# A decoder layer on eight cores: one down product moved behind the last gate products, the last output in halves, one ternary pass moved, and the first value product moved ahead of the scoring

## The chip, the cores and the metric

The kernel runs on the 8 cores of one Trainium2 chip, two dies of four cores. Every core computes one of the 8 sequences of the batch and no core talks to another. A core has five engines with a queue of instructions each: TensorE (PE, matrix products into PSUM), VectorE (DVE), ScalarE (ACT), GpSimd (POOL), and SyncE (SP), which here only starts transfers. The metric is the device time in microseconds (us) of the slowest core. The kernel before has a median of 331.5 us over 3 runs, from 329.52 to 331.63.

## The reference

The input x is (8, 512, 512), the context (8, 64, 512). Three blocks follow each other, each on the layer norm of x and added back to it:

```python
x = x + attn(layernorm(x))      # 16 heads of 32, 8 key heads, rope, causal softmax, @ wo
x = x + xattn(layernorm(x))     # low-rank queries and keys, 64 context rows, masked softmax, @ W_o
x = x + ffn(layernorm(x))       # below

def h_bitlinear(x, w):          # Hadamard rotation, 8-bit activations, ternary weights
    return act_quant(fwht(x)) @ weight_quant(w).T
ffn = h_bitlinear(silu(h_bitlinear(x, w_gate)) * h_bitlinear(x, w_up), w_down)
# act_quant: q = round(x * 127 / max|row|); weight_quant: clip(round(w / mean|w|), -1, 1) * mean|w|
```

The parts below concern the self attention's scores and values, the second half of the cross attention, and the end of the feed forward block.

## The kernel before, in words

All work is written out by hand: each engine has one program, the order in it is fixed, and semaphores hold an engine until another one has come so far. 512 rows of x are four tiles of 128 rows (t = 0 to 3).

**Scoring (lines 751 to 776 of the PE program).** For the row maxima of the self attention the PE computes 32 jobs `scores_for_max(n)` of two 128x512 products (L503) into three pairs of PSUM banks in turn, and DVE takes the maximum of each (`maximum(n)`, L1243). A job can only start when DVE is done with the job three before it. Behind each job stands one filler out of the table `BESIDE`: half a value product `values(t)` (L493, two of four chunks; all four fill PSUM bank t % 2, which ACT copies to `vw`), products for the cross attention, or a `warm_up` product of ones that nobody reads (L398). Ahead of job 0 the PE runs ten such warm-up products while the rotated queries and keys are stacked by transfers. Job 22 is followed by `values_to_outputs` (L474), which needs the bank that `maxima_to_rows(0)` wrote and ACT read.

**Cross attention.** For each half of the rows the PE makes rotary queries (`rope_queries`, L591, eight products in four banks) and DVE multiplies them with the two tables (`rotate_queries`, L1300 and L1301). The PE then scores tile t (`cross_scores`), DVE masks and centres (`mask_and_centre`, L1329, L1332, L1334), ACT takes the exponential (`cross_exp`, L950), DVE sums (`denominators`, L1339, L1341), POOL normalises (`normalise`, L1714), the PE transposes (`cross_transposes`, L638), ACT copies out (`cross_evacuate`, L957) and DVE takes the low part (`cross_low`, L1318). Between these steps DVE makes the weights of the up product ternary in four quarters (`ternary(1, quarter)`, L1211). Each quarter frees a quarter of the buffer `wst`; SP waits for it and loads a quarter of the down weights there, which ACT sums in `magnitudes(2, quarter)` (L909). `magnitudes(2, 2)` stands in ACT's queue directly ahead of `cross_evacuate(0)`.

**Feed forward.** Sixteen groups n (four tiles t, four groups g of 512 columns) go through the PE: `ffn_gate_up(t, (g,))` (L689, gate bank then up bank), and two groups later `ffn_hidden_rotate` (L701). Groups 1 and 3 share the gate bank 3 and the up bank 4. DVE scales the gate (`scaled_gate`, L1379), ACT takes silu (L991), DVE multiplies with the up bank (`hidden`, L1390). For each tile DVE and POOL do the rest of the Hadamard rotation: `pair` (L1399, L1400) after two rotated groups, `butterfly` on POOL (L1734, L1735), `sums_across` and `differences_across` on DVE (L1419, L1423), then two maxima (`ffn_maximum2`, L1429) and five small operations (`ffn_scales2`). ACT rounds to integers (L1005, L1014), the PE transposes them (L713), ACT copies them to `f2qT` (L1021), and `ffn_down(t)` (L726) multiplies with the down weights. `ffn_out(t)` on DVE (L1465) scales and adds, and SP stores the tile. For the last tile DVE does one half of the rotation itself (`high_half`, L1411, L1412), since POOL works on the other.

```python
                if t == NT - 1 and g == 2:
                    ffn_down(0)
```

This puts the down product of tile 0 between the groups (3, 2) and (3, 3) of the PE's queue.

Of the kernel before, what the change touches and what calls it, by code (L numbers as in the profile page):

```python
# [12 lines left out]
P = 128  # L13
# [5 lines left out]
ALU = mybir.AluOpType  # L19
# [4 lines left out]
S, D = 512, 512  # L24
NT, KC = S // P, D // P
# [5 lines left out]
FC, FG = F // P, F // 512  # L31
# [15 lines left out]
BESIDE = [("values", 0, 0), ("values", 0, 1), ("values", 1, 0), ("values", 1, 1),  # L47
# [3 lines left out]
          ("values", 2, 0), ("values", 2, 1), ("values", 3, 0), ("values", 3, 1),  # L51
# [25 lines left out]
DOWN_BANK = [0, 7, 0, 7]  # L77

# [15 lines left out]
def block_kernel(nc, x, seg, ctxT, wq, wk, wv, wo, wkvc, wdq, wuqT, wqr, wuk, wkr2, wkrs2, wuv, wox,  # L94
                 gateT, upT, downT, had, rope_self, rope_cross, krope, iota, ident, out):
    ctx = ExitStack()
    with ctx:
# [161 lines left out]

        def wait_for(engine, name, count):  # L260
            engine.wait_ge(sems[name], count)

        @block.sync
        def _(sp):
# [100 lines left out]
            for t in range(NT):  # L365
                sp.wait_ge(sems["y"], t + 1)
                sp.dma_start(out[t * P:(t + 1) * P, :], xcur[:, t, :]).then_inc(sems["store"], 16)
            sp.wait_ge(sems["store"], 16 * NT)

        @block.tensor  # L370
        def _(pe):

            reader = {}
# [344 lines left out]
            def ffn_down(t):  # L718
                if t == 0:
                    pe.wait_ge(sems["downed"], 4)  # L720
                take(DOWN_BANK[t])
                for half in range(2):
                    wait_for(pe, *transposed_ready(t, half))
                    for c in range(8):
                        k = 8 * half + c
                        mm = pe.matmul(ps[:, DOWN_BANK[t], :], f2qT[:, k, :], down_w[:, k, :], start=k == 0, stop=k == FC - 1)  # L726
                mm.then_inc(sems["down_ps"], 1)
                reader[DOWN_BANK[t]] = ("y", t + 1)

# [21 lines left out]
            warm_up(10, 6)  # L751
# [98 lines left out]
            for n in range(FG * NT + 2):  # L850
# [13 lines left out]
                if t == NT - 1 and g == 2:  # L864
                    ffn_down(0)
# [9 lines left out]
        def _(act):  # L875
# [164 lines left out]
            high_parts(2)  # L1040
            for n in range(32):
# [113 lines left out]
        def _(dve):  # L1155
# [307 lines left out]
            def ffn_out(t):  # L1463
                dve.wait_ge(sems["down_ps"], t + 1)
                dve.scalar_tensor_tensor(xcur[:, t, :], ps[:, DOWN_BANK[t], :], f2s[:, t, 5:6], xcur[:, t, :],  # L1465
                                         ALU.mult, ALU.add).then_inc(sems["y"], 1)
# [57 lines left out]
            ternary(1, 2)  # L1524
            rotate_queries(1)
            denominators(0)
            mask_and_centre(1)
# [58 lines left out]
            ffn_out(0)  # L1586
            pair(NT - 1, 1)
            ffn_maximum2(2, 1)
            ffn_scales2(2)
            high_half(NT - 1)  # L1590
# [220 lines left out]
```

## Time and profile before

| | us |
|---|---|
| median of 3 runs | 331.5 |
| profiled execution, its own time | 330.97 |
| its span, first to last instruction of the slowest core (core 3) | 329.0 |
| spans of the 8 cores | 326.1 to 329.0 |
| busy PE / DVE / ACT / POOL | 306.7 / 248.0 / 165.4 / 127.0 |

The profile shows one execution, on the slowest of its cores. All times in it count from the first instruction of that core. A busy PE is not a PE at its peak: a matmul record covers its pipeline, and records of a run overlap, so starts are compared with starts. The granted clock is the share of full TensorE speed that the chip gave: 1.00 is 2.4 GHz, 0.50 is 1.2 GHz, and 0.81 is a level between them that all cores show in the first half.

### The profile page before, as it was taken

To read this page: it belongs to the slowest core of one execution; us is meant where nothing else is said; L and a number is where in the kernel's file an instruction comes from. 1 tells how busy PE (TensorE), PEld (TensorE's weight loads), DVE (VectorE), ACT (ScalarE), POOL (GpSimd) and SP (SyncE) were. 2 spreads that over 40 slices of the span, in tenths; PEclk is the share of its full clock that TensorE was granted. 3 is DMA by queue.
4 is the path that set the end of the run, shared out by engine and by line. 5 is a ranking of instruction groups with operands and counts; after the bars stand their busy time and mean duration, and the time that the engine had idled before them with its cause. 6 is when DMAs were issued, how large, how long until landed. Compare 5 with 4: busy or idle time off the path is not lost.

```text
span 329.0 us, 5136 instructions; the slowest of 8 cores (326.1 to 329.0 us)
## 1 busy us (share of the span) xinstructions
PE 306.7 (93%) x2028; PEld 227.1 (69%) x2028; DVE 248.0 (75%) x345; ACT 165.4 (50%) x207; POOL 127.0 (39%) x107
## 2 busy tenths in 40 slices
PE   5999999999999999799999979998999999797875
PEld 5888988885433333134499979987879999795642
DVE  2588678878844989845546999897977679997993
ACT  1441211212489758688546550453466734657461
POOL 2368200001037838201615894405100666593500
PEclk9698888888888888578888997999999999999799
DMA  6987999999953016547000163030000000000002
GB/s 180 297 287 117 193 210 132 136 336 310 345 177 101 0 67 180 203 128 253 2 2 2 47 209 129 0 129 0 0 3 2 2 1 2 2 2 0 34 0 96
DMA packets 14023, 35.49 MB, mean 108 GB/s; under 512 B 1744, under 2 KB 2384, under 8 KB 12720
## 3 DMA queue, kind: packets, MB, share of 16 engines
q1 hardware_dynamic: 13344, 34.05, 38.4%
q0 software_dynamic: 656, 1.11, 1.3%
q8 instruction: 16, 0.26, 0.3%
q14 instruction: 7, 0.06, 0.1%
HBM read 29.07 MB, written 1.05 MB: 92 GB/s over the span
## 4 chain that ended last, share of the span: by engine, by line
PE 72%; DVE 16%; issue 5%; ACT 3%; DMA 1%; POOL 0%; SPq 0%; DVEq 0%; ACTq 0%
PE ps L689 7%; PE ps L503 5%; PE ps L560 5%; PE ps L521 5%; PE ps L534 5%; PE ps L591 4%; PE ps L701 4%; PE ps L474 3%; PE ps L584 3%; PE ps L586 3%; PE ps L585 3%; PE ps L576 3%; PE ps L493 3%; PE ps L448 2%; PE ps L406 2%
## 5 line engine op out<-in xcount | busy, mean ns | idle before, releaser
L1243 DVE TENSOR_REDUCE negmax<-ps 128x2 f32<-128x1024 f32 x32 | 38.5, 1222 | 8.5 <-PE ps L503 8.5
L944 ACT ACTIVATE pt<-ps 128x1024 f32<-128x1024 f32 x32 | 31.2, 1023 | 11.1 <-PE ps L521 11.0
L521 PEld LDWEIGHTS ps<-qs,ks 98*128 98x128 f32 x64 | 12.7, 227 | 20.6 <-ACT pt L944 14.3
L503 PE MATMUL ps<-ks,qs 96*128 96x512 f32 x64 | 26.6, 501 | 0.0
L521 PE MATMUL ps<-qs,ks 98*128 98x512 f32 x64 | 23.3, 485 | 1.7 <-ACT pt L944 0.9
L1675 POOL TENSOR_TENSOR psum<-pt,pt 128x1024 f32<-128x1024 f32 x4 | 10.1, 2534 | 28.6 <-ACT pt L944 14.6
L701 PE MATMUL ps<-had_sb,hid 128*128 128x128 f32 x128 | 18.7, 292 | 2.5 <-DVE hid L1390 2.5
L534 PE MATMUL ps<-pt,vw 128*32 128x512 f32 x128 | 20.8, 729 | 0.0
L991 ACT ACTIVATE sgate<-sg 128x512 f32<-128x512 f32 x16 | 10.1, 629 | 20.3 <-DVE sg L1379 20.2
L1287 DVE RECIPROCAL rcp<-ps 128x512 f32<-128x512 f32 x4 | 13.4, 3356 | 8.3 <-issue 5.4
L1681 POOL DMA_DIRECT2D qs<-rows x4 | 2.4, 594 | 44.8 <-ACT rows L935 44.8
L1697 POOL TENSOR_TENSOR vp_lo<-vp,vp_hi 128x512 fp32r<-128x512 f32 x8 | 17.1, 2176 | 4.4 <-ACT vp_hi L1096 4.4
L1734 POOL TENSOR_TENSOR hy<-hx 128x512 f32<-128x512 f32 x7 | 8.9, 1271 | 25.2 <-DVE hx L1400 25.2
L689 PE MATMUL ps<-fqT,up_w 128*128 128x128 bf16 x256 | 16.9, 219 | 1.8 <-DVE hid L1390 1.8
L701 PEld LDWEIGHTS ps<-had_sb,hid 128*128 128x128 f32 x128 | 16.4, 200 | 2.9 <-DVE hx L1400 2.6
L689 PE MATMUL ps<-fqT,gate_w 128*128 128x128 bf16 x256 | 16.9, 219 | 0.8 <-ACT fqT L982 0.8
L1615 POOL TENSOR_SCALAR vare<-mv 128x1 f32<-128x1 f32 x12 | 3.7, 312 | 35.5 <-DVE mv L1169 35.5
L560 PE MATMUL ps<-wo_sb,aT 128*128 128x512 f32 x32 | 17.1, 703 | 0.0
L689 PEld LDWEIGHTS ps<-fqT,gate_w 128*128 128x128 fp8e4 x256 | 15.2, 98 | 2.1 <-ACT fqT L982 1.0
L1714 POOL TENSOR_TENSOR ex<-ex,xrec 128x1024 f32<-128x1024 f32 x4 | 9.5, 2393 | 18.1 <-DVE xrec L1341 18.1
L689 PEld LDWEIGHTS ps<-fqT,up_w 128*128 128x128 fp8e4 x256 | 14.9, 98 | 2.1 <-DVE hid L1390 2.1
L726 PE MATMUL ps<-down_w,f2qT 128*128 128x512 fp8e4 x64 | 14.5, 379 | 1.3 <-ACT f2qT L1021 1.1
(201 smaller groups left out, 842.7 us busy)
## 6 DMA issues: line engine op xcount, KB each, us to landing
wox_sb<-in_wox SPq DMA_DIRECT2D x8, 512.0 KB, 12.5
wst<-in_gateT SPq DMA_DIRECT2D x4, 1024.0 KB, 11.5
wst<-in_upT SPq DMA_DIRECT2D x4, 1024.0 KB, 6.3
wst<-in_downT SPq DMA_DIRECT2D x4, 1024.0 KB, 6.2
qs<-parts SPq DMA_DIRECT2D x24, 128.0 KB, 10.7
wuqT_sb<-in_wuqT SPq DMA_DIRECT2D x2, 768.0 KB, 11.3
ks<-parts SPq DMA_DIRECT2D x12, 128.0 KB, 8.7
xcur<-in_x SPq DMA_DIRECT2D x4, 256.0 KB, 4.9
```

The lines of the kernel that those rows point to most:

```text
L503: mm = pe.matmul(ps[:, b0 + u, :], qs[0:96, h + u, t * P:(t + 1) * P], ks[0:96, h // 2, :], start=True, stop=True)
L521: mm = pe.matmul(ps[:, b0 + u, :], ks[0:98, pair, kt * P:(kt + 1) * P], qs[0:98, 2 * pair + u, :], start=True, stop=True)
L534: mm = pe.matmul(ps[HD * strip:HD * (strip + 1), b, :], vw[:, kt, g * HD:(g + 1) * HD], pt[(8 * c + 2 * kt + strip // 2) % 8][:, 512 * (st ...
L560: mm = pe.matmul(ps[:, t + 2, :], aT[:, c, t * P:(t + 1) * P], wo_sb[:, c, :], start=c == 0, stop=c == KC - 1)
L591: mm = pe.matmul(to, a, b, start=n == 0, stop=stop and n == len(pairs) - 1)
L689: mm = pe.matmul(ps[:, b, u * P:(u + 1) * P], w[:, c, f:f + P], fqT[:, t % 2, c, :], start=c == 0, stop=c == KC - 1)
L701: mm = pe.matmul(ps[:, b, u * P:(u + 1) * P], hid[t % 2][:, 4 * g + u, :], had_sb[:, 0, 0:P].bitcast(F32), start=True, stop=True)
L726: mm = pe.matmul(ps[:, DOWN_BANK[t], :], f2qT[:, k, :], down_w[:, k, :], start=k == 0, stop=k == FC - 1)
L944: act.activation(pt[j % 8][:, :], ps[:, b0:b0 + 2, :].rearrange("p b q -> p (b q)"), ACT.Exp, scale=SELF_SCALE).then_inc(sems["probs"], 1)
L1243: dve.tensor_reduce(negmax[:, t, h:h + 2], ps[:, b0:b0 + 2, :], AX.X, ALU.max, negate=True).then_inc(sems["smax"], 1)
L1287: step(dve.reciprocal(rcp[:, :], ps[:, b + 1, :]))
L1697: pool.tensor_tensor(to, whole, hi.bitcast(F32), ALU.subtract).then_inc(sems[name + "_lo"], 1)
```

## The change

Five edits, which touch the queues of PE, DVE, ACT and SP:

1. `values(0)` stands ahead of the scoring, in place of eight of the ten warm-up products, and ACT copies it out ahead of its own loop. The fillers in `BESIDE` move up: jobs 0 to 3 have `values(1)` and `values(2)`, jobs 16 and 17 `values(3)`, and jobs 18 and 19 a warm-up product each.
2. `ternary(1, 2)` stands behind `denominators(0)` instead of ahead of `rotate_queries(1)`.
3. `ffn_down(0)` stands behind the rotation of group (3, 2), ahead of that of group (3, 3).
4. On DVE `ffn_out(0)` and the last `pair` stand behind the second maximum and the scales of tile 2.
5. The last down product is made in two halves of 256 columns, 32 matmuls instead of 16, the second half in bank 1; output, addition and store of that tile are in halves too.

The end of the PE's queue, around `ffn_down(0)` (`hid1_168` is the hidden tile of t = 3, `f2q` the integers), before:

```order
L689 MATMUL ps<-fqT_164,up_w_93 128x128 x16
L701 MATMUL ps<-had_sb_56,hid1_168 128x128 x4
L726 MATMUL ps<-down_w_57,f2qT_175 128x512 x16
L689 MATMUL ps<-fqT_164,gate_w_92 128x128 x16
L689 MATMUL ps<-fqT_164,up_w_93 128x128 x16
L701 MATMUL ps<-had_sb_56,hid1_168 128x128 x12
L713 MATMUL ps<-ident_b_61,f2q_174 128x128 x16
```

and changed:

```order
L695 MATMUL ps<-fqT_164,up_w_93 128x128 x16
L707 MATMUL ps<-had_sb_56,hid1_168 128x128 x4
L695 MATMUL ps<-fqT_164,gate_w_92 128x128 x16
L695 MATMUL ps<-fqT_164,up_w_93 128x128 x16
L707 MATMUL ps<-had_sb_56,hid1_168 128x128 x8
L735 MATMUL ps<-down_w_57,f2qT_175 128x512 x16
L707 MATMUL ps<-had_sb_56,hid1_168 128x128 x4
L719 MATMUL ps<-ident_b_61,f2q_174 128x128 x16
```

The 16 down matmuls moved past the last gate and up group and past two of the three rotations that followed.

DVE's queue behind the last `hidden`, up to the first operation of `high_half` (`hy_171` is tile 2, `hx_170` tile 3), before:

```order
L1390 TENSOR_TENSOR hid_168<-sgate,ps 128x512
L1429 TENSOR_REDUCE f2s<-hy_171 128x1
L1465 SCALAR_TENSOR_TENSOR xcur<-ps,f2s,xcur 128x512
L1399 TENSOR_TENSOR hx_170<-hx_170,ps 128x512
L1400 TENSOR_TENSOR hx_170<-hx_170,ps 128x512
L1429 TENSOR_REDUCE f2s<-hy_171 128x1
L1435 TENSOR_SCALAR f2s<-f2s,fs 128x1
...
L1442 TENSOR_SCALAR f2s<-f2s,fs 128x1
L1411 TENSOR_TENSOR hy_172<-hx_170 128x4x128
```

and changed:

```order
L1402 TENSOR_TENSOR hid_168<-sgate,ps 128x512
L1441 TENSOR_REDUCE f2s<-hy_171 128x1 x2
L1447 TENSOR_SCALAR f2s<-f2s,fs 128x1
...
L1454 TENSOR_SCALAR f2s<-f2s,fs 128x1
L1411 TENSOR_TENSOR hx_170<-hx_170,ps 128x512
L1412 TENSOR_TENSOR hx_170<-hx_170,ps 128x512
L1479 SCALAR_TENSOR_TENSOR xcur<-ps,f2s,xcur 128x512
L1423 TENSOR_TENSOR hy_172<-hx_170 128x4x128
```

The same operations stand there; the pair and the output of tile 0 moved behind the maxima and scales of tile 2.

DVE's queue in the cross attention, from the end of `mask_and_centre(0)`, before:

```order
L1334 TENSOR_TENSOR ex<-ex,xmax 128x1024
L1211 SCALAR_TENSOR_TENSOR up_w<-wst,wthr,up_w 128x2048
L1300 TENSOR_TENSOR xc<-ps,ropex_sb 128x256
...
L1301 TENSOR_TENSOR xs<-ps,ropex_sb 128x256
L1339 TENSOR_REDUCE xsum<-ex 128x16
L1341 RECIPROCAL xrec<-xsum 128x16
L1329 TENSOR_TENSOR ex<-ps,maskt 128x1024
```

and changed:

```order
L1346 TENSOR_TENSOR ex<-ex,xmax 128x1024
L1312 TENSOR_TENSOR xc<-ps,ropex_sb 128x256
...
L1313 TENSOR_TENSOR xs<-ps,ropex_sb 128x256
L1351 TENSOR_REDUCE xsum<-ex 128x16
L1353 RECIPROCAL xrec<-xsum 128x16
L1223 SCALAR_TENSOR_TENSOR up_w<-wst,wthr,up_w 128x2048
L1341 TENSOR_TENSOR ex<-ps,maskt 128x1024
```

The ternary pass moved past the sixteen rotations and the sums of tile 0.

The diff:

```diff
-BESIDE = [("values", 0, 0), ("values", 0, 1), ("values", 1, 0), ("values", 1, 1),
+BESIDE = [("values", 1, 0), ("values", 1, 1), ("values", 2, 0), ("values", 2, 1),
...
-          ("values", 2, 0), ("values", 2, 1), ("values", 3, 0), ("values", 3, 1),
+          ("values", 3, 0), ("values", 3, 1), ("warm", 0), ("warm", 0),
...
+LAST_BANK = 1
...
+        def output_parts(t):
+
+            return (slice(0, D // 2), slice(D // 2, D)) if t == NT - 1 else (slice(0, D),)
...
             for t in range(NT):
-                sp.wait_ge(sems["y"], t + 1)
-                sp.dma_start(out[t * P:(t + 1) * P, :], xcur[:, t, :]).then_inc(sems["store"], 16)
-            sp.wait_ge(sems["store"], 16 * NT)
+                for part, cols in enumerate(output_parts(t)):
+                    sp.wait_ge(sems["y"], t + part + 1)
+                    sp.dma_start(out[t * P:(t + 1) * P, cols], xcur[:, t, cols]).then_inc(sems["store"], 16)
+            sp.wait_ge(sems["store"], 16 * (NT + 1))
...
             def ffn_down(t):
                 if t == 0:
                     pe.wait_ge(sems["downed"], 4)
-                take(DOWN_BANK[t])
-                for half in range(2):
-                    wait_for(pe, *transposed_ready(t, half))
-                    for c in range(8):
-                        k = 8 * half + c
-                        mm = pe.matmul(ps[:, DOWN_BANK[t], :], f2qT[:, k, :], down_w[:, k, :], start=k == 0, stop=k == FC - 1)
-                mm.then_inc(sems["down_ps"], 1)
-                reader[DOWN_BANK[t]] = ("y", t + 1)
+                for part, cols in enumerate(output_parts(t)):
+                    b = LAST_BANK if part else DOWN_BANK[t]
+                    take(b)
+                    for half in range(2):
+                        if cols.start == 0:
+                            wait_for(pe, *transposed_ready(t, half))
+                        for c in range(8):
+                            k = 8 * half + c
+                            mm = pe.matmul(ps[:, b, cols], f2qT[:, k, :], down_w[:, k, cols], start=k == 0,
+                                           stop=k == FC - 1)
+                    mm.then_inc(sems["down_ps"], 1)
+                    reader[b] = ("y", t + part + 1)
...
                 by_heads(wuk_sb, "kT", half, half)
-            warm_up(10, 6)
+            values(0)
+            warm_up(2, 6)
...
-                if t == NT - 1 and g == 2:
+                if n == FG * NT:
                     ffn_down(0)
...
             high_parts(2)
+            values(0)
             for n in range(32):
...
             def ffn_out(t):
-                dve.wait_ge(sems["down_ps"], t + 1)
-                dve.scalar_tensor_tensor(xcur[:, t, :], ps[:, DOWN_BANK[t], :], f2s[:, t, 5:6], xcur[:, t, :],
-                                         ALU.mult, ALU.add).then_inc(sems["y"], 1)
+                for part, cols in enumerate(output_parts(t)):
+                    dve.wait_ge(sems["down_ps"], t + part + 1)
+                    b = LAST_BANK if part else DOWN_BANK[t]
+                    dve.scalar_tensor_tensor(xcur[:, t, cols], ps[:, b, cols], f2s[:, t, 5:6], xcur[:, t, cols],
+                                             ALU.mult, ALU.add).then_inc(sems["y"], 1)
...
             mask_and_centre(0)
-            ternary(1, 2)
             rotate_queries(1)
             denominators(0)
+            ternary(1, 2)
             mask_and_centre(1)
...
             ffn_maximum2(2, 0)
-            ffn_out(0)
-            pair(NT - 1, 1)
             ffn_maximum2(2, 1)
             ffn_scales2(2)
+            pair(NT - 1, 1)
+            ffn_out(0)
             high_half(NT - 1)
```

## Rows read from the trace of the kernel before

**Rows 1.** The page: span, and granted clock in 40 slices (digits are tenths).
```profile
span 329.0 us, 5136 instructions; the slowest of 8 cores (326.1 to 329.0 us)
PEclk9698888888888888578888997999999999999799
```

**Rows 2.** Spans of all cores and their mean granted clock.
```profile
core 3: 329.0 us, clock 0.880
core 6: 328.9 us, clock 0.893
```

**Rows 3.** Timeline of PE, scoring: start, us, line, operation xcount [idle before, releaser].
```profile
76.14 1.28 PE L474 MATMUL ps<-wox_sb,vT 128*64 128x512 f32 x4 [0.23 <-ACT rows L935]
```

**Rows 4.** Timeline of DVE, scoring: the maxima of jobs 19 to 24.
```profile
72.53 1.22 DVE L1243 TENSOR_REDUCE negmax<-ps 128x2 f32<-128x1024 f32 x1 [0.35 <-PE ps L503]
74.10 3.49 DVE L1243 TENSOR_REDUCE negmax<-ps 128x2 f32<-128x1024 f32 x3 [0.35 <-PE ps L503]
78.20 2.36 DVE L1243 TENSOR_REDUCE negmax<-ps 128x2 f32<-128x1024 f32 x2 [0.61 <-PE ps L503]
```

**Rows 5.** Timeline of DVE and POOL, cross attention.
```profile
193.19 3.39 DVE L1211 SCALAR_TENSOR_TENSOR up_w<-wst,wthr,up_w 128x2048 fp8e4<-128x2048 f32 x1
196.50 0.41 DVE L1300 TENSOR_TENSOR xc<-ps,ropex_sb 128x256 f32<-128x256 f32 x1
...
203.21 1.16 DVE L1329 TENSOR_TENSOR ex<-ps,maskt 128x1024 f32<-128x1024 f32 x1
...
209.43 2.26 DVE L1211 SCALAR_TENSOR_TENSOR up_w<-wst,wthr,up_w 128x2048 fp8e4<-128x2048 f32 x1
...
209.60 3.86 POOL L1714 TENSOR_TENSOR ex<-ex,xrec 128x1024 f32<-128x1024 f32 x1 [4.32 <-DVE xrec L1341]
```

**Rows 6.** Timeline of PE and ACT, cross attention, core 3.
```profile
197.29 0.39 PE L591 MATMUL ps<-qc,wqr_hi 128*128 128x256 f32 x1 [1.81 <-DVE xs L1301]
...
207.88 1.90 ACT L909 ACTIVATE down_w<-wst 128x2048 fp8e4<-128x2048 f32 x1
```

**Rows 7.** One stretch of core 3: PE busy, granted clock, DMA share, GB/s.
```profile
199.00:202.20 3.20, 3.20 (x14) 0.50 0.89 323
```

**Rows 8.** Timeline of PE on core 6, second cross transposes.
```profile
214.55 1.09 PE L638 MATMUL ps<-ident_f,ex 128*128 128x128 f32 x8 [0.63 <-POOL ex L1714]
```

**Rows 9.** The page's DMA issues: KB each, median us to landing.
```profile
wst<-in_gateT SPq DMA_DIRECT2D x4, 1024.0 KB, 11.5
...
wst<-in_downT SPq DMA_DIRECT2D x4, 1024.0 KB, 6.2
...
out<-xcur SPq DMA_DIRECT2D x4, 256.0 KB, 2.0
```

**Rows 10.** Timeline of PE, POOL and ACT, end of the feed forward.
```profile
294.72 3.62 PE L726 MATMUL ps<-down_w,f2qT 128*128 128x512 fp8e4 x16
...
304.76 2.05 PE L701 MATMUL ps<-had_sb,hid 128*128 128x128 f32 x8 [2.46 <-DVE hid L1390]
...
322.11 3.61 PE L726 MATMUL ps<-down_w,f2qT 128*128 128x512 fp8e4 x16 [0.19 <-DVE f2qT L1460]
...
297.42 1.27 POOL L1735 TENSOR_TENSOR hx<-hy 128x512 f32<-128x512 f32 x1
...
296.89 2.17 ACT L1005 ACTIVATE fv<-hy,f2s 128x1024 f32<-128x1024 f32 x2
```

**Rows 11.** Timeline of DVE, end of the feed forward.
```profile
299.26 0.69 DVE L1379 TENSOR_TENSOR sg<-ps,gsc 128x512 f32<-128x512 f32 x1 [2.35 <-PE ps L689]
...
300.47 1.22 DVE L1419 TENSOR_TENSOR hy<-hx 128x1024 f32<-128x1024 f32 x1
...
306.92 0.69 DVE L1399 TENSOR_TENSOR hx<-hx,ps 128x512 f32<-128x512 f32 x1 [0.51 <-PE ps L701]
...
310.30 0.68 DVE L1411 TENSOR_TENSOR hy<-hx 128x512 f32<-128x512 f32 x1
...
325.76 0.75 DVE L1465 SCALAR_TENSOR_TENSOR xcur<-ps,f2s,xcur 128x512 f32<-128x512 f32 x1 [3.14 <-PE ps L726]
```

## The prediction

> **What bounds the kernel now.** I read the page first, then the spans of the cores, then the timelines of the stretches that the change touches, and asked in each which wait ends last. The span is 329.0 us on core 3, with core 6 at 328.9 [rows 1, 2]; the execution's own time, 330.97, lies 1.97 above it. So two cores set the end, and a term counts with what it gives on the worse of the two.
>
> In the scoring the pace is set by two engines in turn. Where a job's filler is half a value product, DVE starts a maximum every 1.57 us (72.53 to 74.10) and stands idle for 0.35 of it, held by PE; where the filler is short, three maxima take 3.49, which is 1.16 each, and DVE is the bound [rows 4]. Before job 23 DVE waits 0.61 for PE, which was held in its turn by the four `L474` products at 76.14, and those by ACT's copy of the maxima [rows 3, 4].
>
> In the cross attention DVE is late: PE waits 1.81 for the rotated queries, which stand behind a ternary pass of 3.39 [rows 5, 6]. Behind that gap core 3 shows 1.2 GHz (0.50) for 3.20 us [rows 7].
>
> At the end DVE is the path. It waits 2.35 for the gate products of group (3, 3), because a down product stands in front of them on PE, and its sums start at 300.47; it reaches `high_half` at 310.30, and from there to the end, 18.7 us, one chain of DVE, PE, DVE and a store runs [rows 10, 11].
>
> **The change part by part.**
>
> *Value product ahead of the scoring.* Eight 128-wide warm-ups become four 256-wide products: the same columns, so job 0 starts when it did. ACT's copy comes in a time when ACT waits for PE. Jobs 0 to 17 keep a filler of the same length. Jobs 18 and 19 lose theirs, so two starts of DVE move from 1.57 to 1.16 apart: 2 x 0.41 = 0.82. PE, freed of two halves, reaches `L474` more than 0.82 earlier, so the 0.61 before job 23 goes too. Sum 1.43. Ends: 0.82 (the 0.61 stays, since ACT's copy is then late) and 1.6 (the idle times plus the 0.08 by which records that follow each other overlap, per job). I take 1.45, near the upper end, because PE's lead is larger than the wait. The stages behind are chains of PE, ACT and DVE that start from here; the loads that they need move earlier too, since SP waits for the fourth value product, which now comes two jobs sooner.
>
> *Ternary pass moved.* DVE ends its centring at 193.2, and the first product to rotate is just finished. Rotations and sums last from 196.50 to 203.21, 6.71 us [rows 5]; so DVE is done at about 200.4, and the ternary pass follows. It took 3.39 with POOL's low parts beside it and 2.26 later [rows 5]; by 200.4 the low parts are over, so I take 2.26 and `mask_and_centre(1)` starts at 202.7 instead of 203.21: 0.5 earlier. With 3.39 it would be 0.6 later; those are the ends for DVE.
>
> PE gains more, since its wait of 1.81 goes and, on core 3, the slow stretch behind it. But it can't keep that. The second cross transposes need POOL's second normalisation, which ends at 209.60 + 3.86 = 213.46 [rows 5]; on core 6, which had no slow stretch, PE already waited 0.63 for it [rows 8]. That normalisation follows DVE, so it moves by 0.5. On core 6 the term is 0.5. On core 3 it is 0.5 plus what PE was late beyond the normalisation, some 0.6 of the 1.6 that half speed cost in 3.20 us: 1.1.
>
> The pass also frees a buffer. The third quarter of the down weights is loaded from 202.7 on instead of 196.6. Landing took 6.2 in the median [rows 9], so 208.9, and ACT's sum of it, at 207.88 before [rows 6], starts 1.0 later, with the copy of the first transposes behind it. DVE needs that copy at 211.1 (209.43 + 2.26 less 0.5), and it now ends at 208.9 + 1.9 + 1.0 = 211.8. The low part of it then ends as late as before, but PE's second transposes, at 213.0, still find it ready. So the 0.5 stands with nothing left beside it.
>
> *Down product moved.* DVE is free at 296.91 (299.26 less 2.35). The gate products of (3, 3) start at 294.72 now, where the down product stood, and are done before that. Gate scaling and `hidden` take 1.21 (299.26 to 300.47), to 298.1; the sums then wait for POOL, which ends at 298.69 [rows 10, 11]. They start at 298.75 instead of 300.47: 1.72. What follows on DVE up to `high_half` is the same work in another order: 9.83 before, with 0.51 of waiting for the last rotation, which ran at half speed behind an idle PE on core 3 [rows 10, 11]. Two dependent maxima now follow each other directly, some 0.15 more. So 1.5 on a core without the 0.51, and 2.1 on core 3.
>
> What is late next: the last rotation now stands behind the down product. The rotation before it waits for ACT's copy of a bank, and ACT has 2.17 of rounding from 296.89, then a silu and that copy, to about 300.1 [rows 10]. Then a rotation of 1.0 (half of the 2.05 that eight took), the down product of 3.6 and a rotation of 1.0 [rows 10]: 305.7. DVE wants it at 306.3, behind the maxima and scales. The slack is 0.6. The down product's output on DVE has no reader but a store.
>
> *Last output in halves.* The last matmul ends where it did, if 32 of 256 columns take what 16 of 512 do (3.61, rows 10). DVE then adds 256 columns: 0.41 for such an operation against 0.75 [rows 5, 11], 0.34 less. I take 0.1 off for the doubled matmuls, whose price no row of this kind shows: between nothing and all of the 0.34. The store lands in 2.0 for 256 KB [rows 9]; for half of it I count no gain, with 0.5 as the upper end. Sum 0.25.
>
> **The sum.** Core 6: 1.45 + 0.5 + 1.5 + 0.25 = 3.7, so 325.2. Core 3: 1.45 + 1.1 + 2.1 + 0.25 = 4.9, so 324.1. The slower sets the span; plus 1.97 the forecast is **327.2 us**. That is 3.8 below the profiled execution's 330.97, which itself lies 0.5 below the median of 331.5.
>
> **The rivals.**
>
> *A load takes the wait's place.* If the third quarter of the down weights lands later than 6.4 us after its start, every us more holds ACT, the copy, DVE's low part and PE's second transposes. The gate quarters took 11.5 [rows 9], but with other loads in flight; here the queue has nothing else until the fourth quarter. Two us late gives 327.2 + 2.0 = 329.2. Chance 0.12.
>
> *The slack of 0.6 fails.* PE stands idle twice between 295.6 and 300.2 (for the up bank, then for ACT's copy). Rows 7 show half speed behind a gap of 1.81, and not on core 6 after the same gap. At 1.2 GHz for 3.2 us the last rotation ends 1.6 later, 1.0 behind DVE's need: 328.2, and a little more if the last down product is hit. Chance 0.15.
>
> *The scoring's gain is lost in the next stage*, if that starts on a transfer or another engine: 327.2 + 1.45 = 328.6. Nothing I read shows such a wait. Chance 0.13.
>
> *The clock stays lower for longer: slower than before.* All through the first half the granted clock is 0.81, and from about 182 us on it is 1.00 but for single dips [rows 1]. A PE without its gaps could bring 0.81 back over the second half. At 0.81 PE work takes 1.23 times as long; it decides from 16 us of bound work on (3.7 / 0.23), and over 30 us costs 6.9, so 334. Against it: PE was busy in nine tenths of the slices after 200 us at 1.00 already. The Trainium skill (TensorE: Matmul & The Clock Gate, Seeing it yourself) says that the chip takes a whole die to 13/16 once three cores run dense matmuls, for as long as the load lasts; the 0.81 of the first half agrees, the 1.00 under an equally busy PE later does not. Chance 0.05.
>
> **How the numbers follow.** The forecast has 0.55, with its own range from 326 to 328.3. The rest is above. The range from 325.0 to 330.2 takes in the upper ends of the terms and all rivals but the last; I leave 0.08 out at either end. About 1% is what a measurement of this kernel tells from no change: 328.2. Faster by over 1%: 0.51 of the forecast, 0.07 of the failed slack, 0.05 of the rest, 0.63. Slower by over 1%: 0.04. Within 1%: 0.33.
>
> **What would show it.** In the changed profile: the scoring's last maximum 1.4 earlier after the same job 0; no PE wait on DVE's rotations, and the second cross transposes still held by POOL; ACT's third sum of down weights ended by a transfer; DVE's wait for the last gate gone and one on POOL before the sums; no wait for the last rotation; `high_half` to end 18.4 instead of 18.7. The prediction is wrong if the first two gains show at their places and not at the first gate product, or if DVE waits for PE at the last pair.

## The result, and the profile after

The changed kernel has a median of 325.79 us over 6 runs (325.14 to 327.48), the kernel before 330.57 over 6. The ratio is 0.9865, with a 95% interval from 0.9818 to 0.9912. So the change is a gain of 1.35%, clear of the measurement. The forecast was 327.2, which is 1.4 above the measured time; the measured time lies inside the range that was named. The ratios here and below leave disturbed runs out.

The page of the changed kernel, and the spans of some cores (the execution took 325.35):

```profile
span 323.2 us, 5146 instructions; the slowest of 8 cores (305.4 to 323.2 us)
PEclk9988888888768888578888999999999999999999
...
core 0: 305.4 us, clock 0.989
core 2: 323.2 us, clock 0.894
core 3: 320.8 us, clock 0.901
core 6: 322.0 us, clock 0.901
```

Against [rows 1] the second half shows no dip any more. Cores 0 and 1 ran the first half at full clock (more on that at the end); the comparison below is with cores 2 to 7, which had 0.81 there, as all cores had before. Core 2 is the slowest.

DVE in the scoring, core 2, the maxima of jobs 4, 5, 17 and from 18 on, to be held against [rows 4]:

```profile
46.20 1.23 DVE L1255 TENSOR_REDUCE negmax<-ps 128x2 f32<-128x1024 f32 x1 [0.35 <-PE ps L509]
48.09 1.22 DVE L1255 TENSOR_REDUCE negmax<-ps 128x2 f32<-128x1024 f32 x1 [0.66 <-PE ps L509]
...
67.00 1.22 DVE L1255 TENSOR_REDUCE negmax<-ps 128x2 f32<-128x1024 f32 x1 [0.78 <-PE ps L509]
68.58 8.04 DVE L1255 TENSOR_REDUCE negmax<-ps 128x2 f32<-128x1024 f32 x7 [0.35 <-PE ps L509]
77.01 5.89 DVE L1255 TENSOR_REDUCE negmax<-ps 128x2 f32<-128x1024 f32 x5 [0.39 <-PE ps L509]
```

The seven maxima without a pause are what the change was to bring. New are the two idle times of 0.66 and 0.78. Before, the maxima of jobs 5 and 17 waited 0.37 and 0.35 (core 3):

```profile
50.89 1.23 DVE L1243 TENSOR_REDUCE negmax<-ps 128x2 f32<-128x1024 f32 x1 [0.37 <-PE ps L503]
...
69.38 1.22 DVE L1243 TENSOR_REDUCE negmax<-ps 128x2 f32<-128x1024 f32 x1 [0.35 <-PE ps L503]
```

ACT and PE of the changed kernel at the same two places, core 2. Each time PE's filler starts some 0.15 behind the end of ACT's copy (46.05 and 64.98):

```profile
45.68 0.37 ACT L940 COPY vw<-ps 128x256 f32<-128x256 f32 x1 [2.78 <-PE ps L499]
...
64.40 0.58 ACT L890 COPY vT<-ps 128x512 f32<-128x512 f32 x1 [2.61 <-PE ps L454]
...
46.19 1.26 PE L467 MATMUL ps<-kT,wuqT_sb 128*128 128x64 f32 x8
...
65.13 1.31 PE L499 MATMUL ps<-wv_sb,xT 128*128 128x256 f32 x4 [0.17 <-ACT vT L890]
```

DVE, PE, ACT and POOL in the cross attention, core 2:

```profile
191.69 0.42 DVE L1312 TENSOR_TENSOR xc<-ps,ropex_sb 128x256 f32<-128x256 f32 x1 [0.35 <-PE ps L597]
...
198.41 2.26 DVE L1223 SCALAR_TENSOR_TENSOR up_w<-wst,wthr,up_w 128x2048 fp8e4<-128x2048 f32 x1
200.59 1.22 DVE L1341 TENSOR_TENSOR ex<-ps,maskt 128x1024 f32<-128x1024 f32 x1
...
205.44 1.22 DVE L1351 TENSOR_REDUCE xsum<-ex 128x16 f32<-128x1024 f32 x1 [1.12 <-ACT ex L961]
...
210.94 1.09 PE L644 MATMUL ps<-ident_f,ex 128*128 128x128 f32 x8 [1.48 <-POOL ex L1728]
...
205.74 1.91 ACT L920 ACTIVATE down_w<-wst 128x2048 fp8e4<-128x2048 f32 x1 [0.33 <-DMA wst<-in_downT]
...
198.57 3.86 POOL L1728 TENSOR_TENSOR ex<-ex,xrec 128x1024 f32<-128x1024 f32 x1 [3.56 <-DVE xrec L1353]
207.03 3.86 POOL L1728 TENSOR_TENSOR ex<-ex,xrec 128x1024 f32<-128x1024 f32 x1 [4.60 <-DVE xrec L1353]
```

The wait of PE for DVE's rotations [rows 6] is gone, and the second cross transposes still wait for POOL, as they did on core 6 [rows 8].

The end of the feed forward, DVE and PE of core 2, against [rows 10, 11]:

```profile
295.63 1.22 DVE L1431 TENSOR_TENSOR hy<-hx 128x1024 f32<-128x1024 f32 x1 [0.62 <-POOL hx L1749]
...
303.21 0.68 DVE L1411 TENSOR_TENSOR hx<-hx,ps 128x512 f32<-128x512 f32 x1
...
304.40 0.75 DVE L1479 SCALAR_TENSOR_TENSOR xcur<-ps,f2s,xcur 128x512 f32<-128x512 f32 x1
305.06 0.68 DVE L1423 TENSOR_TENSOR hy<-hx 128x512 f32<-128x512 f32 x1
...
320.61 0.48 DVE L1479 SCALAR_TENSOR_TENSOR xcur<-ps,f2s,xcur 128x256 f32<-128x256 f32 x1 [1.26 <-PE ps L735]
...
293.87 1.07 PE L695 MATMUL ps<-fqT,up_w 128*128 128x128 bf16 x16 [1.20 <-DVE hid L1402]
...
297.01 1.16 PE L707 MATMUL ps<-had_sb,hid 128*128 128x128 f32 x8 [1.12 <-ACT hx L1009]
298.00 3.62 PE L735 MATMUL ps<-down_w,f2qT 128*128 128x512 fp8e4 x16
301.45 1.05 PE L707 MATMUL ps<-had_sb,hid 128*128 128x128 f32 x8
...
316.86 3.71 PE L735 MATMUL ps<-down_w,f2qT 128*128 128x256 fp8e4 x32 [0.19 <-DVE f2qT L1472]
```

Starts of named instructions, taken core by core from the timelines, give the stretches. Where two values are divided by a stroke, the lower is that of cores with no half clock in the stretch:

| stretch, us | before | after, cores 2 to 7 |
|---|---|---|
| job 0 to the end of the last maximum | 47.4 | 46.6 |
| end of the last maximum to the end of `mask_and_centre(0)` | 103.6 to 104.7 | 102.6 to 105.7 |
| end of `mask_and_centre(0)` to the first gate product | 51.8 / 52.2 to 52.4 | 51.2 to 51.7 |
| gate products of group (3, 0) to `sums_across(2)` | 14.85 | 13.12 |
| `sums_across(2)` to `high_half` | 9.2 / 9.8 | 9.43 |
| `high_half` to the landing of the last store | 18.3 | 17.8 |

The span ends 0.4 behind that landing, so from `high_half` to the end of the span it is 18.15 instead of 18.7. No edit touches the second row. Its median is 103.8 before and 103.9 after, but its spread over the cores is larger than most of the gains, and core 2, the slowest core after, has its largest value. With the medians of the cores (51.4 in the third row) the gains of the other rows are 0.8 + 0.4 + 1.7 - 0.2 + 0.5 = 3.2 against a core that had no half clock before, and 0.8 + 1.0 + 1.7 + 0.4 + 0.5 = 4.4 against one that had it in both places. The stretch from the first gate product to that of group (3, 0) is the same 40.0 to 0.02.

### The profile page after: what moved, and what is told of

Same layout as the page of the kernel before. It is cut to its first block, busy times and chain, and to the rows that moved or that the text cites. A ratio compares the mean times of both kernels' runs of the same rounds, so it can differ in the third digit from the quotient of the medians.

```text
span 323.2 us, 5146 instructions; the slowest of 8 cores (305.4 to 323.2 us)
## 1 busy us (share of the span) xinstructions
PE 302.1 (93%) x2032; PEld 221.6 (69%) x2032; DVE 248.1 (77%) x346; ACT 165.2 (51%) x207; POOL 126.8 (39%) x107
## 4 chain that ended last, share of the span: by engine, by line
PE 68%; DVE 19%; issue 4%; ACT 3%; POOL 3%; DMA 1%; SPq 0%; DVEq 0%; ACTq 0%
PE ps L695 7%; PE ps L509 5%; PE ps L566 5%; PE ps L527 5%; PE ps L540 5%; PE ps L597 3%; PE ps L480 3%; PE ps L707 3%; PE ps L590 3%; PE ps L592 3%; PE ps L499 3%; PE ps L591 3%; PE ps L582 3%; PE ps L454 3%; PE ps L467 2%
## 5 line engine op out<-in xcount | busy, mean ns | idle before, releaser
L527 PE MATMUL ps<-qs,ks 98*128 98x512 f32 x64 | 24.1, 500 | 1.7 <-ACT pt L955 0.9
L540 PE MATMUL ps<-pt,vw 128*32 128x512 f32 x128 | 21.7, 759 | 0.0
L1002 ACT ACTIVATE sgate<-sg 128x512 f32<-128x512 f32 x16 | 10.0, 628 | 19.4 <-DVE sg L1391 19.3
L1695 POOL DMA_DIRECT2D qs<-rows x4 | 2.4, 594 | 42.7 <-ACT rows L946 42.7
L707 PE MATMUL ps<-had_sb,hid 128*128 128x128 f32 x128 | 17.8, 282 | 1.1 <-ACT hx L1009 1.1
L1728 POOL TENSOR_TENSOR ex<-ex,xrec 128x1024 f32<-128x1024 f32 x4 | 11.5, 2880 | 17.6 <-DVE xrec L1353 17.6
L1711 POOL TENSOR_TENSOR vp_lo<-vp,vp_hi 128x512 fp32r<-128x512 f32 x8 | 15.1, 1921 | 4.2 <-ACT vp_hi L1108 4.2
L707 PEld LDWEIGHTS ps<-had_sb,hid 128*128 128x128 f32 x128 | 15.6, 192 | 1.5 <-ACT hx L1009 1.3
L735 PE MATMUL ps<-down_w,f2qT 128*128 128x512 fp8e4 (+1 forms) x80 | 14.6, 336 | 1.7 <-ACT f2qT L1032 1.5
```

Source lines behind the costliest of these rows:

```text
L527: mm = pe.matmul(ps[:, b0 + u, :], ks[0:98, pair, kt * P:(kt + 1) * P], qs[0:98, 2 * pair + u, :], start=True, stop=True)
L540: mm = pe.matmul(ps[HD * strip:HD * (strip + 1), b, :], vw[:, kt, g * HD:(g + 1) * HD], pt[(8 * c + 2 * kt + strip // 2) % 8][:, 512 * (st ...
L707: mm = pe.matmul(ps[:, b, u * P:(u + 1) * P], hid[t % 2][:, 4 * g + u, :], had_sb[:, 0, 0:P].bitcast(F32), start=True, stop=True)
L735: mm = pe.matmul(ps[:, b, cols], f2qT[:, k, :], down_w[:, k, cols], start=k == 0, stop=k == FC - 1)
L1711: pool.tensor_tensor(to, whole, hi.bitcast(F32), ALU.subtract).then_inc(sems[name + "_lo"], 1)
L1728: pool.tensor_tensor(e, e, xrec[:, t, :].unsqueeze(2).broadcast_to([P, H, LK]), ALU.mult).then_inc(sems["xprob"], 1)
```

## The experiments

They ran on two chips, `after_again` to `ternary_later` on one and the rest on the other. In both the clock is another than in the result above: the clock row of a page there shows the first half at 1.00 but for dips, and the kernel before takes 317.6 and 317.7 instead of 330.6. Such a row, of `c_alone`:

```profile
PEclk9799999958999999779999998999999999999999
```

That made them a second test, since PE is faster there in the scoring. The stretches come from one profiled execution of each kernel, the ratios from runs against the kernel before.

### One edit at a time

`a_alone`, the value product ahead of the scoring:

```diff
-BESIDE = [("values", 0, 0), ("values", 0, 1), ("values", 1, 0), ("values", 1, 1),
+BESIDE = [("values", 1, 0), ("values", 1, 1), ("values", 2, 0), ("values", 2, 1),
...
-          ("values", 2, 0), ("values", 2, 1), ("values", 3, 0), ("values", 3, 1),
+          ("values", 3, 0), ("values", 3, 1), ("warm", 0), ("warm", 0),
...
-            warm_up(10, 6)
+            values(0)
+            warm_up(2, 6)
...
             high_parts(2)
+            values(0)
```

> The kernel before with the first edit alone: values(0) ahead of the scoring, the fillers moved up. Theory 1, the edits add up and each keeps the gain that its own stretch shows in the trace of the changed kernel: from job 0 to the end of the last maximum 46.6 us instead of 47.4, that is 0.8 less, the same 0.8 at the first gate product and at the end; the time falls by 0.8 (some 0.25%). Theory 2, the scoring's gain is lost in the next stage unless the ternary pass has moved too: 0.8 less at the last maximum, 0.3 or less at the first gate product, time unchanged. In both, job 4 starts late by 0.3 and job 17 by 0.4 because a filler finds its PSUM bank not yet copied out. On the clock: if the removal of eight dependent warm-up products is what lets some pairs of cores keep the full clock over the first half in the changed kernel, that shows here and not in the three other kernels of this call nor in the kernel before; if it is chance, it shows in any of them.

`b_alone`, the ternary pass:

```diff
-            ternary(1, 2)
             rotate_queries(1)
             denominators(0)
+            ternary(1, 2)
```

> The kernel before with the second edit alone: ternary(1, 2) behind denominators(0). Theory 1: from the end of mask_and_centre(0) to the start of mask_and_centre(1) 9.3 us instead of 9.9 on a core that had no half clock there and 10.3 on one that had it, so 0.65 to 1.0 less at the first gate product and at the end (0.2 to 0.3%). Theory 2, the load of the third quarter of the down weights, which now starts behind the rotations, takes it back: ACT's copy of the first transposes and the second transposes late, 0.3 or less left at the first gate product. The late half clock of 3.4 us at the last rotation stays, since the down product is where it was.

`c_alone`, the down product and DVE's order behind it:

```diff
-                if t == NT - 1 and g == 2:
+                if n == FG * NT:
                     ffn_down(0)
...
-            ffn_out(0)
-            pair(NT - 1, 1)
             ffn_maximum2(2, 1)
             ffn_scales2(2)
+            pair(NT - 1, 1)
+            ffn_out(0)
```

> The kernel before with the third and fourth edit alone: ffn_down(0) behind the rotation of group (3, 2), and DVE's pair and output of tile 0 behind the scales of tile 2. Theory 1: DVE's wait of 2.35 for the last gate products goes, sums_across(2) starts 1.7 earlier against the first gate product, high_half 1.7 earlier on a core without the half clock and 2.1 on one with it; the end 1.7 to 2.1 earlier (0.5 to 0.6%). No half clock in the last 40 us, since PE no longer waits 2.46 ahead of the last two rotations. Theory 2, the gain at the sums needs the stage before to be early as well (POOL's butterfly or ACT's rounding holds it): 1.0 or less at high_half.

`d_alone`, the halves of the last product (`output_parts`, as in the change):

> The kernel before with the fifth edit alone: the last down product, its output and its store in halves. Theory 1: nothing changes up to the start of the last down product; from there to the end 0.5 less, of which DVE's half addition gives 0.27 to 0.34 and the smaller last store some 0.25; time 0.15% less, which can't be told from no change by the runs, only by the trace. Theory 2, the 32 smaller matmuls cost more than the 16: the last one ends 0.3 later and the end is where it was.

The stretches of these kernels. The scoring is that of the cores which do not wait for transfers in it (more on that below), and the tail is again that from `high_half` to the landing of the last store:

| kernel | ratio, 95% interval | scoring | centring to first gate | (3, 0) to sums | to `high_half` | tail |
|---|---|---|---|---|---|---|
| a_alone | 0.9948 [0.9908, 0.9988] | 41.36 | 51.8 / 52.2 | 14.85 | 9.23 / 9.83 | 18.3 |
| b_alone | 0.9976 [0.9932, 1.0019] | 41.24 | 51.2 | 14.85 | 9.23 / 9.84 | 18.3 |
| c_alone | 0.9952 [0.9898, 1.0005] | 41.24 | 52.2 | 13.12 | 9.43 | 18.3 |
| d_alone | 1.0025 [0.9986, 1.0063] | 41.24 | 52.2 | 14.85 | 9.23 / 9.84 | 17.8 |

Each edit acts in its own stretch and nowhere else; theory 1 holds for b, c and d to 0.2. Edit b gives 0.6 to 1.1, c gives 1.53 without the half clock (1.73 less 0.20) and 2.13 with it, d gives 0.5. The intervals of b, c and d contain 1, so the runs see none of these three singly. That d's ratio lies above 1 while its tail is 0.3 to 0.5 shorter on every core shows what a single edit's runs can't tell.

c also takes the late half clock away. Without its edit the last two rotations stand behind an idle PE, and on the cores with the late half clock they take 2.05, as in this row of `b_alone` (PE, core 3); in `c_alone`, as in the changed kernel, all eight cores have 9.43 there.

```profile
285.39 2.05 PE L701 MATMUL ps<-had_sb,hid 128*128 128x128 f32 x8 [2.46 <-DVE hid L1390]
```

For a, theory 1 fell at this clock: the scoring is 0.1 longer and not 0.8 shorter. DVE's maxima, core 3, first `a_alone`, then `c_alone`, whose scoring is that of the kernel before:

```profile
39.20 6.54 DVE L1245 TENSOR_REDUCE negmax<-ps 128x2 f32<-128x1024 f32 x5 [0.71 <-PE ps L503]
46.20 14.41 DVE L1245 TENSOR_REDUCE negmax<-ps 128x2 f32<-128x1024 f32 x11 [0.46 <-PE ps L503]
...
60.96 1.22 DVE L1245 TENSOR_REDUCE negmax<-ps 128x2 f32<-128x1024 f32 x1
62.55 17.26 DVE L1245 TENSOR_REDUCE negmax<-ps 128x2 f32<-128x1024 f32 x15 [0.37 <-PE ps L503]
```

```profile
39.00 21.09 DVE L1243 TENSOR_REDUCE negmax<-ps 128x2 f32<-128x1024 f32 x16 [0.68 <-PE ps L503]
...
60.45 19.06 DVE L1243 TENSOR_REDUCE negmax<-ps 128x2 f32<-128x1024 f32 x16
```

Two things cancel here. The edit's two waits for a bank are there (0.46 and 0.37); they cost 0.3 up to job 16 and 0.5 behind it. And what the edit was to bring is there too, though smaller. At this clock the fillers hold DVE only a little: the first sixteen maxima, with a filler behind each job, take 21.1, which is 1.32 each, and the last sixteen of `banks` (18.36, below), most of them behind short fillers, 1.15. The gain behind job 16 can be seen alone on cores that had to wait for transfers ahead of that job (below), since ACT had copied the bank by then. DVE on two such cores, core 0 of `d_alone`, whose scoring is that of the kernel before, then core 6 of `a_alone`:

```profile
61.51 19.30 DVE L1253 TENSOR_REDUCE negmax<-ps 128x2 f32<-128x1024 f32 x16
```

```profile
64.07 18.59 DVE L1245 TENSOR_REDUCE negmax<-ps 128x2 f32<-128x1024 f32 x16 [1.46 <-PE ps L503]
```

The other cores agree, as far as they show no half clock behind job 16. From its first product to the end of the last maximum they take 20.0 in the order before and 19.8 in the changed order, but 19.3 in the changed order where the core had waited for the transfers for 0.3 or more. So the edit is worth 0.7 at this clock as well, and its own two waits take 0.8 of it back on cores that meet both.

### The changed kernel, its banks, and two further moves

`after_again` is the changed kernel. `banks` exchanges the banks of fillers that follow each other (ACT's copies read the exchanged banks):

```diff
-                b = t % 2
+                b = (t + 1) % 2
...
-                by_heads(wuk_sb, "kT", half, half)
+                by_heads(wuk_sb, "kT", half, 1 - half)
...
-          ("values", 3, 0), ("values", 3, 1), ("warm", 0), ("warm", 0),
+          ("values", 3, 0), ("values", 3, 1), ("warm", 1), ("warm", 1),
```

> The changed kernel once more, on the chip of the three other kernels of this call. Theory 1, the four edits add up: against the stretches of the kernels with one edit each, scoring 41.4 at full clock (46.6 at 0.81), the middle from the end of mask_and_centre(0) to the start of mask_and_centre(1) 9.3, last gate group to sums_across(2) 13.1, tail from high_half 17.8 to 18.0; time 0.9 to 1.3% under the kernel before, the more the longer the clock stays at 0.81, since the scoring's gain is only there where PE is the slower of the two engines. Theory 2, part of the gain was the chip's: ratio within 0.5% of 1.

> The changed kernel with the PSUM banks 0 and 1 exchanged for values, and for the heads' keys ahead of the scoring, and jobs 18 and 19 warming bank 1, so that no filler of the scoring follows one of its own bank. Theory 1, the missing 0.6 of the scoring's term are two waits for ACT's copy of a bank (job 4's filler behind values(2), job 16's behind the second vT): the step of 0.3 before the sixth maximum and the one of 0.4 before the eighteenth go; from job 0 to the end of the last maximum 0.6 to 0.75 less than in the changed kernel at a clock of 0.81 (45.9 instead of 46.6), and 0.1 to 0.3 less at full clock, where DVE is the slower engine (41.1 instead of 41.36). Theory 2, PE is held there by DVE and not by the bank: both steps stay, 0.1 or less.

`late_outputs`:

```diff
-DOWN_BANK = [0, 7, 0, 7]
+DOWN_BANK = [0, 7, 3, 2]
...
             pair(NT - 1, 1)
-            ffn_out(0)
             high_half(NT - 1)
...
             ffn_integers2(NT - 1)
-            ffn_out(1)
+            ffn_out(0)
             ffn_int2T(NT - 1)
+            ffn_out(1)
```

> The changed kernel with ffn_out(0) behind the last rounding instead of ahead of high_half, ffn_out(1) behind the last copy of integers, and the down products of tiles 2 and 3 in banks 3 and 2, so that they need not wait for these outputs. Theory 1, DVE alone is the path from sums_across(2) to the last rounding, so that what stands in its queue there counts in full: high_half starts 0.6 earlier against sums_across(2) (8.8 instead of 9.43), the end 0.6 earlier. Theory 2, the path is already shared with PE's last rotation or with ACT's rounding of tile 2, and DVE meets a wait of up to 0.6 at another place: high_half 0.6 earlier and the end where it was.

`ternary_later`:

```diff
-            ternary(1, 2)
             mask_and_centre(1)
+            ternary(1, 2)
...
-            magnitudes(2, 2)
             cross_evacuate(0)
             cross_evacuate(1)
             cross_exp(2)
-            magnitudes(2, 3)
+            magnitudes(2, 2)
             cross_exp(3)
+            magnitudes(2, 3)
```

> The changed kernel with ternary(1, 2) one step later still, behind mask_and_centre(1), where DVE waits 1.1 for ACT's exponential, and ACT's sums of the last two quarters of the down weights behind the copies and exponentials that DVE waits for. Theory 1, the middle is bound by the chain of mask, exponential, sums, POOL's normalisation and the second cross transposes: denominators(1) end 1.2 earlier against the end of mask_and_centre(0), the second cross transposes, the first gate product and the end 1.2 earlier. Theory 2, the third quarter of the down weights, loaded 3.6 later, takes it back: the weights' sums late, the first gate product where it was or later.

| kernel | ratio, 95% interval | the stretch in question | in `after_again` |
|---|---|---|---|
| after_again | 0.9899 [0.9843, 0.9956] | | |
| banks | 0.9886 [0.9813, 0.9958] | scoring 40.52 at best, 42.7 to 46.9 on six cores | 41.36 |
| late_outputs | 0.9883 [0.9813, 0.9953] | sums to `high_half` 8.89 | 9.43 |
| ternary_later | 0.9880 [0.9786, 0.9974] | centring to second cross transposes 18.45 | 19.6 |

The edits add up: `after_again` lies 1.0% under the kernel before (its interval and 0.9865's overlap), and its stretches are those of the four single kernels.

`banks`, DVE of core 1: neither of the two waits is left, and theory 1 holds as to the cause. It gains 0.84, more than the 0.1 to 0.3 that I expected of it here, and its 40.52 lie 0.72 under the 41.24 of the order before. So with the banks exchanged the first edit does gain at full clock. No run shows the exchange at 0.81.

```profile
38.40 21.06 DVE L1255 TENSOR_REDUCE negmax<-ps 128x2 f32<-128x1024 f32 x16 [0.49 <-PE ps L509]
...
59.82 18.36 DVE L1255 TENSOR_REDUCE negmax<-ps 128x2 f32<-128x1024 f32 x16
```

But on six cores it meets another wait, in front of job 16. PE of core 0, and the granted clock of the stretches around it (time, PE busy, clock, DMA share, GB/s):

```profile
61.28 1.00 PE L454 MATMUL ps<-kvT,wuv_sb 128*128 128x64 f32 x8
65.78 1.19 PE L509 MATMUL ps<-ks,qs 96*128 96x512 f32 x2 [3.50 <-issue]
...
55.00:61.00 6.00, 6.00 (x49) 1.00 1.09 132
61.50:65.50 4.00, 0.79 (x8) 0.87 1.10 132
66.00:71.00 5.00, 5.00 (x13) 0.50 1.06 204
```

The profile names no releaser. By the program PE waits there for the six transfers that stack the queries of jobs 16 to 23 (`stack2a`); in the trace the last of them lands at 65.7, and the product starts at 65.78. On core 7 of `c_alone` it lands at 68.0 and PE, idle for 5.19, starts at 68.08. At 0.81 the maximum of job 16 starts at 64 to 67 and these transfers land 5 to 8 us earlier (57.5 to 61.1 on cores 2 to 7 of the changed kernel), so nothing waits. At full clock PE catches up with them, and on four of these six cores it pays again at half clock behind the gap. Of all 88 cores profiled in the experiments none starts job 16 sooner than 0.09 behind the last landing, and on the 40 whose PE paused ahead of it, it starts 0.09 to 0.10 behind: with the order of the kernel before 14 of 24 cores (three executions), with the changed order, which brings job 16 0.3 later, 14 of 48 (six), with `banks` and `combo`, where it comes as early as before, 12 of 16 (two). Cores that wait long enough also gain the 0.7 above in full. Both fit the 0.5% that the runs give `a_alone`; that they are the whole reason is argued, not shown.

`late_outputs` and `ternary_later` came out as theory 1 said: DVE alone is the path from the sums to the last rounding, so one output (0.74) moved off it is worth 0.54; and behind `mask_and_centre(1)` the ternary pass lies in a wait that DVE has anyway. (This run also moves ACT's sums; what they do alone was not run.) Its rows, DVE of core 3:

```profile
184.92 2.34 DVE L1223 SCALAR_TENSOR_TENSOR up_w<-wst,wthr,up_w 128x2048 fp8e4<-128x2048 f32 x1
187.19 1.21 DVE L1351 TENSOR_REDUCE xsum<-ex 128x16 f32<-128x1024 f32 x1
```

The sums start right behind the pass, with no wait for ACT, where the changed kernel waited 1.12 (205.44 above).

### Together

`late_tern` has the last two moves, `combo` these and the banks, `after_third` is the changed kernel.

> The changed kernel with the moves of the kernels late_outputs and ternary_later together. Theory 1, both stretches lie on one path and the gains add up: the middle from the end of mask_and_centre(0) to the second cross transposes 18.5 instead of 19.6, sums_across(2) to high_half 8.9 instead of 9.4, every core 1.7 us shorter than the changed kernel, about 0.5%. Theory 2, what is gained in the middle is lost before the gate products or behind them: one of the two stretches between is longer by as much.

> The kernel late_tern with the exchanged banks of the kernel banks as well. Theory 1, at full clock the exchange gains 0.84 on cores whose stacking transfers have landed before job 16 (scoring 40.5 instead of 41.36), but moves job 16 up against those transfers, so that more cores wait there and then run at half clock for 3.4 us or more: median core 0.8 shorter or equal, slowest core as in late_tern or later. At a clock of 0.81, where job 16 comes some 4 us behind the transfers, 0.75 less on every core. Theory 2, the waits of the kernel banks at job 16 were chance and have nothing to do with the exchange: every core 0.8 shorter than in late_tern, the slowest too.

> The changed kernel, as the measure for the two others of this call on the same chip: 0.9 to 1.3% under the kernel before; the stretches as in the kernel after_again.

| kernel | ratio, 95% interval | scoring, least / most | centring to second transposes | sums to `high_half` |
|---|---|---|---|---|
| after_third | 0.9821 [0.9736, 0.9906] | 41.36 / 42.96 | 19.6 | 9.43 |
| late_tern | 0.9855 [0.9760, 0.9950] | 41.34 / 45.45 | 18.45 | 8.89 |
| combo | 0.9770 [0.9692, 0.9848] | 40.54 / 43.41 | 18.45 | 8.88 |

The gains add up in the stretches of both. In the runs `combo` is the fastest kernel measured here, 2.3% under the kernel before; its interval overlaps that of the changed kernel, so that it beats that one too rests on the stretches: 1.15 + 0.55 on all cores, and up to 0.8 in the scoring. Of its theory 1 only half held: five of its cores waited for the transfers, but four of these stay within 0.7 of the best in the scoring, one waited long, and none ran at half clock behind the wait. In `late_tern` four cores waited for the same transfers (over 42), and its time does not show its stretches.

## Why the prediction was right, step by step

**The scoring: the mechanism right, the term too large (1.45 foreseen, 0.84 measured).** Jobs 18 and 19 and the wait before job 23 gave what was worked out: the two waits that were missed, 0.66 instead of 0.37 and 0.78 instead of 0.35, are 0.72 together, and 0.84 + 0.72 = 1.56. The step that failed is "jobs 0 to 17 keep a filler of the same length". The length is kept, the bank is not: with one value product fewer in front, the keys' filler of job 4 follows `values(2)` in bank 0, and `values(3)` follows the values' heads in bank 1, and each waits for ACT's copy (46.05 to 46.19 and 64.98 to 65.13 above). `banks` shows, at full clock, that they go when the banks alternate. My lower end of 0.82, reasoned from a copy of ACT that comes late, was right in number and wrong in place. No later stage took the gain away: the stretch up to the centring has the same median as before, so that rival fell as far as this spread can tell. At full clock the gain from job 18 on is 0.7 and the two waits cost 0.8, so that `a_alone` shows nothing there and `banks` shows the gain.

**The ternary pass: right.** Against a core without the half clock 0.4 in the median (0.5 foreseen) and 0.6 in the experiments, against one with it 1.0 (1.1 foreseen). The 0.4 is smaller since the first rotation waits for PE's product, 0.35 on core 2 and up to 0.85 on core 5, where the prediction had that product just finished. The pass took the 2.26 that was chosen and not 3.39. POOL's second normalisation is still what ends last. Not foreseen: the first one now takes 3.86 instead of 1.90 on the cores read, with the pass beside it (198.57 and 198.41 above). PE waits 0.89 for it on core 2, but then 1.48 for the second one, so it costs nothing. The load rival fell: ACT's third sum ends its idle time on a transfer, as foreseen, but the load landed 5.0 us (core 2) to 6.3 us (core 6) behind the pass, inside the 6.4 that were allowed. ACT waits 0.33 and 1.56 for it there, and DVE's low part on core 6 waits 0.36 for the copy behind it, where 0.7 was worked out.

**The down product: right, and the largest term.** The sums start 1.73 earlier (1.72 foreseen) and wait 0.62 for POOL. The dependent maxima cost 0.20 (0.15 foreseen), so 1.53 and 2.13 (1.5 and 2.1 foreseen). The slack of 0.6 at the last rotation held, with 0.7: it ends at 302.50 and DVE takes it at 303.21. The idle times of PE there are 1.20 and 1.12, and no core of the changed kernel shows half clock behind them, so the rival that feared it fell.

**The halves: half of the true size (0.25 foreseen, 0.5 measured).** DVE's addition gives 0.27, and 32 matmuls take 3.71 instead of 3.61, as assumed. The store was the mis-sized term: 128 KB land in 1.7 where 256 KB took 2.0 [rows 9], and I had counted nothing.

**The lower clock for longer: fell.** The second half shows 1.00 throughout. The Trainium skill (TensorE: Matmul & The Clock Gate, Seeing it yourself), cited for that rival, has the limiter take a whole die down; the trace of the changed kernel disagrees, since cores 0 and 1 ran at 1.00 while cores 2 and 3 of their die ran at 0.81.

**The sum.** 3.7 was foreseen for a core without half clock and 4.9 for one with it; 3.2 and 4.4 came. The forecast took the smaller one, because core 6, which had none, was within 0.1 of the slowest. But core 6 was there by its late start: job 0 came at 42.5 on it, 42.2 on core 3 and 39.1 to 40.9 on the others, and that changes from execution to execution (36.2 to 42.4 in the experiments, alike with either order). So over many runs the slowest core is more likely one with half clocks, and the gain nearer to the larger sum: 330.57 less 4.4 is 326.2, and 325.79 was measured. This is argued, since the kernel before has one profiled execution at this clock. The 0.4 that remain are within the spread of the runs. That the forecast came as near as 1.4 is in part luck. The choice of core made it too high and the scoring's term made it too low; with the scoring's true term and the same core it would have been 327.8.

## What to carry to other kernels

When products are moved up in a list of fillers, check not only their length but which PSUM bank each follows and who empties it: two neighbours in one bank cost 0.3 to 0.4 here, twice. A stretch that shows no gain need not mean that the idea gives none: at 1.00 the same edit brought 0.7 and lost 0.8 by waits of its own, and only a run that changed the banks alone showed both. And edits of half a per cent are told by the distance between two named instructions, which mostly repeats to 0.02 us, sooner than by the time of the slowest of eight cores.

## What the runs showed of the hardware

The level of 0.81 belongs neither to a kernel alone nor to a die. In the profiled execution of the changed kernel cores 0 and 1 had 1.00 while core 2 had 0.81, each with a few dips to 0.50. PE's stretches, core 0, then core 2:

```profile
45.00:115.00 70.00, 66.57 (x375) 1.00 0.74 202
```

```profile
45.00:78.00 33.00, 32.57 (x178) 0.81 0.88 203
```

That is worth 15 to 18 us to these cores (305.4 and 305.6 against 320.8 to 323.2). In six of eight executions of it whose cores were listed, some cores ran like that, always in pairs (0 and 1, 2 and 3, 4 and 5, 6 and 7), and since the others set the time, it gains nothing. On the chips of the experiments nearly all cores ran at 1.00, with the kernel before too, and now and then two or four of them did not: cores 2 and 3 of one execution of the kernel before had 326.1 and 326.4 us at a mean clock of 0.90, the six others 308.0 to 314.6. So the test named with `a_alone`, whether the removed warm-up products set cores free, decided nothing there; whether the change makes free pairs more frequent is open. And a PE at full clock turned a hidden set of transfers into the wait that spreads the cores by up to 8 us in the scoring.
